# Two transformer blocks on eight cores: the masks' load split off, one VectorE sum put ahead of the tables, four engine orders laid out anew

## The diff under test

The masks leave the tables' load and become a load of their own (256 of the 1,024 columns, 128 KB), issued behind the values' weights; GpSimd's cast of the masks waits for that load. VectorE's first sum of squares (`a.red.0.0`) stands ahead of the first table beat (`w.tab.0`), and `w.tab.1` stands ahead of the first rotary product. The lists of TensorE, VectorE, ScalarE and GpSimd are laid out anew with the same beats, the 14 `warm` beats included. Among the moves: `w.split_up.7` and `w.split_up.0`, which stood around `b.fw_unit`, come behind `a.nrm.0.1`; `w.split_up.4` comes behind `b.nrm.1.0`; the second half of the experts' second weights (`w.load_w2.1`) is loaded behind `a.cm.0` and no longer in the first block; at the end `a.attend_out` comes behind `a.out.7`.

The head of the four lists, the other moved beats that are named, and all of the code that is not a list (runs of unmoved or reordered list entries left out as "..."):

```diff
 TURNS = {
     "PE": """
-        b.warm.0 a.turn_x b.warm.1 b.warm.2 a.qk.0.0.1 a.qk.0.0.0 b.warm.3 a.qk.0.1.0 b.turn_x b.warm.4 b.warm.5 a.qk.0.1.1 b.warm.6 b.qk.0.0.1 b.warm.7
-        b.warm.8 a.v.0.0 b.warm.9 b.qk.0.0.0 b.warm.10 b.warm.11 b.fw_q a.turn_c.0.0.0 a.turn_s.0.0.0 a.v.0.1 b.warm.12 a.turn_c.0.0.1 b.warm.13
+        b.warm.0 b.warm.1 a.turn_x b.warm.2 b.warm.3 a.qk.0.0.1 a.qk.0.0.0 a.qk.0.1.0 b.warm.4 b.warm.5 b.warm.6 b.turn_x b.warm.7 b.warm.8 a.qk.0.1.1
+        b.qk.0.0.1 b.warm.9 b.warm.10 b.warm.11 b.warm.12 b.warm.13 b.qk.0.1.0 b.qk.0.0.0 a.v.0.0 b.fw_q a.v.0.1 a.turn_c.0.0.0 a.turn_s.0.0.0 a.turn_c.0.0.1
...
-        b.attend a.attend b.out.6 a.attend_out a.out.7 b.attend_out b.out.7
+        b.up.6.0 a.up.7.1 a.out.6 a.turn_w.0 b.up.6.1 b.out.5 a.turn_w.1 b.up.7.0 b.up.7.1 a.attend b.turn_w.0 a.up.7.0 b.turn_w.1 b.out.6 b.attend a.out.7
+        a.attend_out b.attend_out b.out.7
     """,
     "DVE": """
-        a.momx a.xn a.hxb b.momx b.xn w.tab.0 a.red.0.0 b.hxb a.cos.0.0.0 w.tab.1 a.sin.0.0.0 a.cos.0.1.0 a.red.0.1 a.unit.0.0 a.sin.0.1.0 a.unit.0.1
-        a.cos.0.0.1 a.cos.0.1.1 a.sin.0.1.1 a.sin.0.0.1 b.red.0.0 b.fw_norm a.max.0.0.0 b.cos.0.0.0 b.unit.0.0 b.sin.0.0.0 a.max.0.1.1 b.sin.0.0.1 b.cos.0.0.1
-        a.max.0.0.1 b.red.0.1 b.cos.0.1.0 b.sin.0.1.0 a.max.0.1.0 a.scale.0.0.1 a.scale.0.0.0 a.scale.0.1.1 b.unit.0.1 b.max.0.0.1 b.cos.0.1.1 a.scale.0.1.0
-        b.sin.0.1.1 b.max.0.0.0 w.split_up.7 b.fw_unit b.max.0.1.0 w.split_up.0 b.scale.0.0.0 b.scale.0.0.1 a.h2.0.0 b.max.0.1.1 a.lnm.0.0 a.h2.0.1
+        a.momx a.xn a.hxb b.momx b.xn a.red.0.0 w.tab.0 b.hxb w.tab.1 a.cos.0.0.0 a.sin.0.0.0 a.red.0.1 a.unit.0.0 a.cos.0.1.0 a.cos.0.0.1 a.sin.0.1.0
+        a.unit.0.1 a.sin.0.0.1 a.cos.0.1.1 b.red.0.0 b.fw_norm a.max.0.0.1 a.sin.0.1.1 b.sin.0.0.0 b.cos.0.0.0 a.max.0.0.0 b.unit.0.0 b.red.0.1 b.cos.0.1.0
+        a.max.0.1.1 b.sin.0.1.0 b.cos.0.0.1 b.sin.0.0.1 a.scale.0.0.1 a.max.0.1.0 a.scale.0.0.0 b.unit.0.1 b.max.0.0.1 b.cos.0.1.1 b.sin.0.1.1 a.scale.0.1.0
+        a.scale.0.1.1 b.max.0.0.0 b.fw_unit b.max.0.1.0 b.scale.0.0.1 b.scale.0.0.0 a.h2.0.0 b.max.0.1.1 a.lnm.0.0 a.h2.0.1 b.scale.0.1.0 a.lnm.0.1 a.nrm.0.0
+        b.scale.0.1.1 a.nrm.0.1 w.split_up.0 b.h2.0.0 a.fw_act.0 b.lnm.0.0 w.split_up.5 w.split_up.1 a.res.0 b.fw_act.0 w.split_up.6 b.nrm.0.0 w.split_up.7
...
     "Activation": """
-        a.hx a.sq.0.0.1 a.xt a.sq.0.0.0 b.hx b.xt a.sq.0.1.1 a.sq.0.1.0 a.rs.0.0 b.sq.0.0.1 a.v.0.0 a.rs.0.1 b.fw_sq a.tq.0.0.0 a.v.0.1 b.sq.0.0.0 a.tq.0.0.1
+        a.hx a.sq.0.0.1 a.xt a.sq.0.0.0 b.hx a.rs.0.0 a.sq.0.1.1 b.xt a.sq.0.1.0 a.rs.0.1 a.v.0.0 b.sq.0.0.1 b.sq.0.0.0 a.v.0.1 b.fw_sq a.tq.0.0.1 a.tq.0.0.0
...
     "Pool": """
-        a.rsx b.rsx w.bqs w.band a.lnr.0.0 a.lnr.0.1 b.lnr.0.0 w.load_w2.0 b.lnr.0.1 a.lnr.1.0 w.load_w2.1 a.lnr.1.1 b.lnr.1.0 b.lnr.1.1 a.rsy.0 a.rsy.1
-        b.rsy.0 b.rsy.1 b.cm.0 a.cm.0 a.cm.1 b.cm.1
+        a.rsx b.rsx w.bqs w.band a.lnr.0.0 a.lnr.0.1 b.lnr.0.0 b.lnr.0.1 w.load_w2.0 a.lnr.1.0 a.lnr.1.1 b.lnr.1.0 b.lnr.1.1 a.rsy.0 a.rsy.1 b.rsy.0 b.rsy.1
+        a.cm.0 w.load_w2.1 a.cm.1 b.cm.1 b.cm.0
     """,
 }
@@ -288,7 +288,7 @@
         EXPERT_OUT, MISC = 2, 3
 
 
-        load_names = "ident tables fast small wq0 wk0 wv0 vmix0 vmix1 wqkv1 wo w1 w2 m_w1 m_w1_hi m_w2_0 m_w2_1 m_b2".split()
+        load_names = "ident tables band fast small wq0 wk0 wv0 vmix0 vmix1 wqkv1 wo w1 w2 m_w1 m_w1_hi m_w2_0 m_w2_1 m_b2".split()
         x_loaded = [sem(f"x{s}_loaded") for s in range(SLOTS)]
         loaded = {n: sem(f"{n}_loaded") for n in load_names}
         stored = sem("stored")
@@ -354,8 +354,10 @@
             load("wk0", wqkv0[:, INNER:2 * INNER], w["wqkv"][0][:, INNER:2 * INNER])
             sp.dma_start(x0[:, TILES:2 * TILES], xv[1]).then_inc(x_loaded[1], 16)
             load("wq0", wqkv0[:, 0:INNER], w["wqkv"][0][:, 0:INNER])
-            load("tables", tables[:], w["tables"])
+            rotary = sum(TABLE_COLS.values()) - TABLE_COLS["band"]
+            load("tables", tables[:, 0:rotary], w["tables"][:, 0:rotary])
             load("wv0", wqkv0[:, 2 * INNER:], w["wqkv"][0][:, 2 * INNER:])
+            load("band", tables[:, rotary:], w["tables"][:, rotary:])
             load("fast", fast[:], w["fast"])
             load("small", small[:], w["small"])
             load("wo", wo[:], w["wo"].rearrange("l (j p) n -> p l j n", p=P))
@@ -419,7 +421,7 @@
                     pool.wait_ge(*after("DVE", s, "momy", a))
                     root(rstd[:, j:j + 1], meanvar[:, j, 1:2], 1e-5, ALU.add).then_inc(*done("Pool", s))
                 if name == "band":
-                    pool.wait_ge(loaded["tables"], 16)
+                    pool.wait_ge(loaded["band"], 16)
                     nc.gpsimd.tensor_copy(bandb[:].rearrange("p t n -> p (t n)"), table["band"]).then_inc(*done("Pool", s))
                     nc.gpsimd.dma_start(m_w1_hi[:], w["m_w1"]).then_inc(loaded["m_w1_hi"], 16)
                 if name == "bqs":
```

More of the change, by code:

```diff
@@ L53 @@
     "PE": """
-        b.warm.0 a.turn_x b.warm.1 b.warm.2 a.qk.0.0.1 a.qk.0.0.0 b.warm.3 a.qk.0.1.0 b.turn_x b.warm.4 b.warm.5 a.qk.0.1.1 b.warm.6 b.qk.0.0.1 b.warm.7
-        b.warm.8 a.v.0.0 b.warm.9 b.qk.0.0.0 b.warm.10 b.warm.11 b.fw_q a.turn_c.0.0.0 a.turn_s.0.0.0 a.v.0.1 b.warm.12 a.turn_c.0.0.1 b.warm.13
-        a.turn_c.0.1.1 a.turn_c.0.1.0 a.turn_s.0.1.1 a.turn_s.0.1.0 a.turn_s.0.0.1 b.qk.0.1.0 a.sim.0.0 a.sim.0.1 b.qk.0.1.1 b.v.0.0 b.turn_c.0.0.1
-        b.turn_s.0.0.1 b.turn_c.0.0.0 b.turn_s.0.0.0 b.v.0.1 b.sim.0.0 a.turn_p.0.0.0 a.turn_p.0.1.1 a.turn_p.0.0.1 b.turn_c.0.1.0 b.turn_s.0.1.0 a.pv.0.0
@@ L58 @@
[L58 to L73, removed]
@@ L74 @@
-        b.attend a.attend b.out.6 a.attend_out a.out.7 b.attend_out b.out.7
+        b.warm.0 b.warm.1 a.turn_x b.warm.2 b.warm.3 a.qk.0.0.1 a.qk.0.0.0 a.qk.0.1.0 b.warm.4 b.warm.5 b.warm.6 b.turn_x b.warm.7 b.warm.8 a.qk.0.1.1
+        b.qk.0.0.1 b.warm.9 b.warm.10 b.warm.11 b.warm.12 b.warm.13 b.qk.0.1.0 b.qk.0.0.0 a.v.0.0 b.fw_q a.v.0.1 a.turn_c.0.0.0 a.turn_s.0.0.0 a.turn_c.0.0.1
+        a.turn_c.0.1.0 a.turn_s.0.0.1 a.turn_c.0.1.1 a.turn_s.0.1.0 a.sim.0.0 b.qk.0.1.1 a.turn_s.0.1.1 b.v.0.0 a.sim.0.1 b.turn_c.0.0.0 b.turn_s.0.0.0
@@ new lines @@
+        b.v.0.1 b.turn_c.0.0.1 b.turn_s.0.0.1 a.turn_p.0.0.1 b.sim.0.0 a.turn_p.0.0.0 b.turn_c.0.1.0 b.turn_s.0.1.0 a.pv.0.0 b.turn_c.0.1.1 b.turn_s.0.1.1
+        a.turn_p.0.1.1 a.turn_p.0.1.0 b.sim.0.1 a.pv.0.1 a.fw_turn.0 a.wo.0.0 b.turn_p.0.0.1 a.wo.0.1 a.ln.0.0 b.turn_p.0.0.0 a.fw_up.0 a.ln.0.1 b.fw_turn.0
+        b.pv.0.0 b.turn_p.0.1.0 a.hn.0.0 b.wo.0.0 a.hn.0.1 b.turn_p.0.1.1 a.gate.0.0.2 b.ln.0.0 b.fw_up.0 a.fw_down.0 a.gate.0.1.0 a.gate.0.1.2 a.gate.0.1.1
+        a.gate.0.0.0 a.gate.0.0.1 b.pv.0.1 b.hn.0.0 b.fw_down.0 a.down.0.0.2 a.down.0.0.0 a.down.0.0.1 b.wo.0.1 a.down.0.1.2 a.down.0.1.0 b.gate.0.0.0
@@ new lines @@
+        a.down.0.1.1 b.gate.0.0.1 b.gate.0.0.2 a.qk.1.0.0 b.ln.0.1 a.qk.1.0.1 a.qk.1.1.0 b.down.0.0.2 b.down.0.0.0 b.down.0.0.1 a.qk.1.1.1 b.qk.1.0.0 b.hn.0.1
+        a.v.1.0 b.qk.1.0.1 a.turn_c.1.0.0 b.gate.0.1.2 b.gate.0.1.0 b.gate.0.1.1 a.v.1.1 a.turn_s.1.0.0 a.turn_c.1.0.1 a.turn_s.1.0.1 a.turn_c.1.1.0
+        a.turn_s.1.1.0 a.sim.1.0 b.down.0.1.2 a.turn_c.1.1.1 a.turn_s.1.1.1 b.down.0.1.0 b.down.0.1.1 a.sim.1.1 b.qk.1.1.0 b.qk.1.1.1 b.v.1.0 b.turn_c.1.0.0
+        a.turn_p.1.0.1 a.turn_p.1.0.0 b.turn_c.1.0.1 b.turn_s.1.0.0 b.turn_s.1.0.1 a.pv.1.0 b.sim.1.0 a.turn_p.1.1.1 b.v.1.1 a.wo.1.0 b.turn_c.1.1.0
@@ new lines @@
+        b.turn_s.1.1.0 a.turn_p.1.1.0 a.fw_turn.1 b.turn_c.1.1.1 b.turn_s.1.1.1 a.pv.1.1 a.ln.1.0 b.sim.1.1 b.turn_p.1.0.1 a.hn.1.0 a.wo.1.1 a.gate.1.0.2
+        b.turn_p.1.0.0 a.fw_up.1 a.gate.1.0.0 a.ln.1.1 b.pv.1.0 a.gate.1.0.1 b.wo.1.0 a.hn.1.1 b.turn_p.1.1.1 b.turn_p.1.1.0 b.ln.1.0 a.gate.1.1.2 b.fw_turn.1
+        a.fw_down.1 b.pv.1.1 a.gate.1.1.0 a.gate.1.1.1 a.down.1.0.2 b.wo.1.1 a.down.1.0.0 a.down.1.1.2 a.down.1.0.1 a.down.1.1.0 a.down.1.1.1 b.ln.1.1
+        b.fw_up.1 b.hn.1.0 a.x1.0 a.x1.1 b.gate.1.0.0 b.gate.1.0.2 b.gate.1.0.1 b.hn.1.1 b.fw_down.1 a.y.0 b.gate.1.1.2 a.y.1 b.down.1.0.2 b.gate.1.1.0
@@ new lines @@
+        b.gate.1.1.1 a.project a.project_v a.project_g b.down.1.1.2 b.down.1.0.0 b.down.1.0.1 a.scores.0 b.down.1.1.0 b.down.1.1.1 a.scores.1 b.x1.0 a.up.0.0
+        a.up.0.1 b.x1.1 a.turn_comb a.up.1.0 a.expert_bias b.y.0 a.up.1.1 b.y.1 a.out.0 a.up.2.1 b.project_g b.project a.up.2.0 a.out.1 a.up.3.0 b.project_v
+        b.scores.1 b.scores.0 a.up.3.1 b.turn_comb b.up.0.1 b.up.0.0 a.out.2 b.up.1.0 b.up.1.1 a.up.4.0 b.out.0 a.up.4.1 b.expert_bias b.up.2.0 b.up.2.1
+        a.out.3 b.out.1 a.up.5.1 a.up.5.0 b.up.3.1 a.out.4 b.out.2 b.up.4.1 b.up.3.0 a.up.6.1 a.up.6.0 b.up.4.0 b.out.3 b.up.5.0 b.up.5.1 b.out.4 a.out.5
@@ L79 @@
-        a.max.0.0.1 b.red.0.1 b.cos.0.1.0 b.sin.0.1.0 a.max.0.1.0 a.scale.0.0.1 a.scale.0.0.0 a.scale.0.1.1 b.unit.0.1 b.max.0.0.1 b.cos.0.1.1 a.scale.0.1.0
```

(19 more changed lines are left out.)

20 lines of the change are left out of this document (13 added, 7 removed).

## The program it belongs to

```python
xn = layernorm(x)
# block 0: the query path of a fast-weight attention, plus two local-attention layers
x = x + L0_attn(xn) + L0_ffn(xn)
#   L0_ffn, twice (DEPTH = 2):
#     h = shift_token(x); q, k, v = split(h @ wqkv)          # 8 heads of 64
#     q, k = l2norm(q) * q_scale, l2norm(k) * k_scale
#     q, k = rotary_xpos(q, k)                               # cos and sin tables, one pair for q, one for k
#     o = softmax(mask(8 * q @ k.T)) @ v                     # window of 64 and the one before: band masks
#     x = x + o @ wo
#     h = layernorm(shift_token(x)) * lg + lb
#     a, g = split(h @ w1 + b1); x = x + (a * gelu(g)) @ w2 + b2
xn = layernorm(x)
# block 1: attention (full, compressed and top-64 softmaxes) and 8 experts of width 512, top 2
x = x + L1_attn(xn) + L1_ffn(xn)
```

## Baseline

| | before |
|---|---|
| time, median of 3 | 191.66 us (191.37 to 191.71) |
| time of the profiled execution | 191.57 us |
| its span (slowest core; all 188.6 to 189.7) | 189.7 us |
| TensorE matmul busy | 177.4 us (94%) |
| VectorE busy | 159.8 us (84%) |
| ScalarE busy | 128.3 us (68%) |
| GpSimd busy | 17.9 us (9%) |
| chain that ended last, by engine | TensorE 56%, VectorE 25%, issue 8%, DMA 4%, ScalarE 4% |
| granted TensorE clock | 1.00 in all slices |

### Profiler output for the unedited kernel

How to read it: one execution, slowest core, us unless ns; L and a number is a source line. 1 busy time by engine, 2 the same in 40 slices (tenths; PEclk the granted TensorE clock), 3 DMA queues, 4 the chain that set the end, 5 groups by cost and what they waited for, 6 DMA issues and landing times.

```text
span 189.7 us, 4581 instructions; the slowest of 8 cores (188.6 to 189.7 us)
## 1 busy us (share of the span) xinstructions
PE 177.4 (94%) x1578; PEld 149.6 (79%) x1578; DVE 159.8 (84%) x515; ACT 128.3 (68%) x383; POOL 17.9 (9%) x45
## 2 busy tenths in 40 slices
...
DMA packets 5397, 12.84 MB, mean 68 GB/s; under 512 B 461, under 2 KB 3327, under 8 KB 4863
## 3 DMA queue, kind: packets, MB, share of 16 engines
...
## 4 chain that ended last, share of the span: by engine, by line
PE 56%; DVE 25%; issue 8%; DMA 4%; ACT 4%; SPq 1%; POOL 0%; DVEq 0%; ACTq 0%
PE ps L916 49%; DMA tables<-in_tables 4%; PE ps L919 3%; DVE ssq L744 3%; DVE bufA L619 3%; PE ps L923 3%; DVE qk_sum L713 2%; DVE bufC L619 2%; DVE bufB L619 2%; DVE m_w_lo L619 1%; DVE tables L619 1%; ACT bufB L524 1%; DVE hT L782 1%; ACT qkT L517 1%; DVE stats L645 1%
## 5 line engine op out<-in xcount | busy, mean ns | idle before, releaser
L578 ACT ACTIVATE qkT<-ps,small 128x256 f32<-128x256 f32 x64 | 25.7, 478 | 14.1 <-PE ps L916 14.1
L916 PE MATMUL ps<-m_w,qkT 128*128 128x128 f32 x256 | 30.9, 275 | 0.0
L524 ACT ACTIVATE bufB<-ps,ssq 128x128 f32<-128x128 f32 x64 | 28.8, 473 | 1.9 <-DVE ssq L745 1.7
L916 PEld LDWEIGHTS ps<-m_w,qkT 128*128 128x128 f32 x256 | 29.9, 192 | 0.1
L916 PE MATMUL ps<-wqkv,hT 128*128 128x512 f32 x48 | 24.8, 612 | 3.8 <-DVE bufA L619 2.4
L916 PE MATMUL ps<-x_hi,m_w_hi 128*128 128x256 f32 x64 | 19.5, 305 | 0.0
L916 PE MATMUL ps<-x_hi,m_w_lo 128*128 128x256 f32 x64 | 17.9, 280 | 0.0
L916 PE MATMUL ps<-x_lo,m_w_hi 128*128 128x256 f32 x64 | 17.9, 280 | 0.0
L916 PEld LDWEIGHTS ps<-wqkv,hT 128*128 128x128 f32 x48 | 7.5, 190 | 8.4 <-issue 4.2
L916 PE MATMUL ps<-hnT,w 128*128 128x128 f32 (+1 forms) x96 | 13.8, 280 | 0.2 <-ACT hnT L539 0.2
L524 ACT ACTIVATION_READ_ACCUMULATOR bufB<-ps,ssq 128x1 f32 x64 | 13.9, 218 | 0.0
...
## 6 DMA issues: line engine op xcount, KB each, us to landing
...
```

The source lines that it names most:

```text
L524: last = nc.scalar.activation(bufB[:, j, heads_of(h)].rearrange("p a b -> p (a b)")[:, i * P:(i + 1) * P], bank[:, 2 * t + h, i * P:(i + 1 ...
L578: last = nc.scalar.activation(hbuf[:, s, a % 2, 2 * t + i, :], bank[:, 1 - t, S * i:S * (i + 1)], ACT.Relu, bias=m_b1[:, a, 2 * t + i:2 * ...
L916: return nc.tensor.matmul(out, a, b, start=start, stop=stop, skip_group_check=shared)
```

## A guess before measuring

VectorE was taken to set the pace until about 45 us, with TensorE nearly full from then on. Gains of 0.3 and 0.5 us gave 0.8 us less, from 191.66 to 190.9 us, range 189.8 to 192.1 us.

## Timing with the edit

The edit hardly moved the run time (+0.25%).

The changed kernel takes 191.78 us against 191.44 us (medians over the 20 runs of each kernel). The ratio is 1.0025, 95% interval 1.0014 to 1.0036: slower by 0.25%, about 0.5 us. The prediction was 190.9 us and faster. Each experiment is compared with the kernel before as it ran beside it: 191.27 us beside the first four, 191.17 us beside the next two, 191.14 us beside the last two.

A forecast was written before the change was run, and what follows sets the result against it.

The forecast's parts named there:

- Step 1: At VectorE's first table beat: the sum put ahead fills the 0.48 us wait for the tables' load; 0.3 us less.
- Step 2: Around the fast-weight unit, from 43.87 us: two weight splits of 0.61 us each move behind tile a's layernorm; 0.5 us less.
- The rival that I named: After 50 us: new TensorE and ScalarE lists block ready beats, three 0.48 us gaps, 193.1 us; chance of slower 0.20.

The follow-up runs named there:

- the first four: Against the kernel before: split load and sum ahead alone 1.0010; new lists, old load 1.0037; new load and lists to 47 us only 1.0021; new lists behind only 0.9999.
- the next two: Kernel before with two splits moved to about 53 us: 191.19 us; with new lists behind 47 us and three splits taken behind 99 us: 191.47 us.
- the last two: Changed kernel with two swaps of VectorE's list undone: 191.48 us; kernel before with one product added at 13.3 us: 191.85 us.

## Looking back

### Why the prediction was wrong

**The outcome and its cause.** The kernel became 0.25% slower (191.44 to 191.78 us), where I had forecast 0.8 us less. The time lies inside the range that I gave, but neither of the two gains that I had added up came, and the cost was not in my sum. The loss is made in the first 47 us: with the new load and lists up to 47 us and the old lists behind, the kernel took 191.78 us (ratio 1.0021, 1.0009 to 1.0034, against the kernel before as it ran beside it, 191.27 us), and with the old ones up to 47 us and the new lists behind, 191.34 us (0.9999, 0.9983 to 1.0016). The engine that carries it is VectorE. From 13 to 45 us it waits for nothing longer than 0.15 us, on any core of any profile, and its delay reaches the end in full: one product of 0.61 us added at 13 us made the kernel before 0.67 us slower (1.0035, 1.0021 to 1.0049). And the new order makes VectorE late. From the end of the last beat in front of the reordered ones (a beat is one engine's step of one tile in its list; this one, `b.xn`, normalises sequence b and ends at 10.2 us) to a maximum at 44 us, by when both orders have done the same VectorE work, four kernels with the old order took 33.13 to 33.39 us and three with the new order 33.52 to 33.81 us, means over the cores. That is 0.40 us on average, against a loss of 0.5 us. By these traces about half of it comes from the sum of squares put ahead, which now waits for ScalarE's square on every core, and half from places behind it.

**Step 1, the sum ahead of the tables (forecast 0.3 us less; the step failed).** VectorE's first sum of squares was put ahead of the table beat, which had waited for its load. I read a gap of 0.48 us for the tables on the slowest core and took it that the sum would fill it. Two things were wrong. First, the gap was that core's: over the eight cores of the same profile VectorE's table beat started 0.18 us behind the beat ahead of it, and on three cores with no wait at all. Second, the sum has an input of its own that comes no earlier, ScalarE's square of q: it ended at 10.39 us as a mean over the cores, and the table beat had started at 10.41 us. On all eight cores of the changed kernel the sum starts 0.03 us after that square ends (10.58 and 10.61 us as means). The square hangs on the queries' weights and a product of TensorE, so on cores where those weights land late the sum starts 0.9 us behind the beat ahead of it. Where no load is late, the sum put ahead still starts 0.14 us behind that beat, while the table beat had started 0.09 us before that beat's end. With the load split and the sum put ahead, all else as before, the kernel took 191.39 us, ratio 1.0010 (0.9996 to 1.0024): nothing won. With the table beat first again, the second table beat put back behind the first cosine product and all else as changed, the wait behind `b.xn` is gone on all cores, and that kernel stands at 1.0012 (0.9995 to 1.0028) against the kernel before, the changed one at 1.0025. So the sum put ahead exchanged a wait that only some cores had for one that every core has. That splitting the load took the tables' wait away is not shown: with one load as before and only two splits moved much later in the list, the profile has a wait for the tables on one core alone, starting 0.08 us behind the beat ahead.

**Step 2, the splits of the experts' weights out of the way (forecast 0.5 us less; the step failed).** Two VectorE operations that compute the low part of an expert's weights moved from their ends at 44.2 and 48.1 us to 60.9 and 54.9 us (means over the cores). I took TensorE's gaps from 35 to 45 us, 1.58 us on the slowest core, as what the move could win back. But these are the gaps (TensorE's timeline of the kernel before, core 3; in brackets the idle time and what ended it):

```profile
35.91 1.12 PE L916 MATMUL ps<-wqkv,hT 128*128 128x512 f32 x2 [1.10 <-DVE bufA L619]
43.21 0.66 PE L923 MATMUL ps<-ident,bufA 128*128 128x128 f32 x4 [0.42 <-DVE bufA L619]
44.54 0.60 PE L916 MATMUL ps<-bandb,identb 128*128 128x512 bf16 x2 [0.24 <-ACT qkT L517]
```

The first two, 0.91 us of the first inside the stretch and 0.42 us, ended with rotary products of VectorE at 35.86 and 43.16 us, and the third with a ScalarE copy of what the second product had made. The first split began at 43.87 us, behind both products, so moving the splits could touch none of the gaps. What did come earlier, the fast-weight unit, gave TensorE other work from 45 to 50 us, and the gaps came back from 50 to 60 us (1.07 us instead of 0.55). With these two splits moved and nothing else the kernel took 191.19 us, ratio 1.0004 (0.9993 to 1.0014).

**The premise under both, that a gap of TensorE is what can be won or lost.** It does not hold behind 50 us. With the old lists up to 47 us and the new ones behind, TensorE's gaps from 60 to 100 us were 1.51 us instead of 0.95 us, means over the cores, and the ratio was 0.9999 (0.9983 to 1.0016).

**The rival that I named** had the slowness come from gaps in TensorE's full stretch behind 50 us. That it might get slower was right, the place was not: the new lists behind 47 us cost nothing by themselves.

**What was not seen.** The rest of the new order up to 44 us adds about as much as the sum put ahead. Where the first row maximum now follows the fast-weight norm, which ends 0.4 us earlier, it starts 0.11 us behind it, where it had followed at once; and where the second table beat stands directly ahead of the first product that reads tables, that product starts 0.03 us behind it, where the next product had started 0.08 us before its end. From 13.5 to 44 us the profiles of the new order take 0.15 to 0.22 us more than the kernel before. The later values' product of TensorE (18.4 against 16.9 us) and one later copy of ScalarE (24.8 against 21.0 us) look far worse in the timeline, and show in no VectorE wait over 0.15 us from 13 to 45 us.

**Behind 50 us VectorE does not set the pace alone.** VectorE had hardly a wait from 13 to 100 us, and I took from this in an experiment that work taken from it would pay until there. Three splits (1.83 us) taken out at 57 to 61 us won less than 0.1 us by 97 us; VectorE waited 1.3 us for a GELU instead. From 80 to 100 us TensorE, VectorE and ScalarE of the kernel before are each busy 94 to 97% of the time:

```profile
80.00:90.00 10.00, 9.59 (x82) 6.34 (x80) 9.64 (x25) 9.34 (x33) 0.00 (x0) 1.00 0.09 20
90.00:100.00 10.00, 9.86 (x130) 7.44 (x131) 9.54 (x24) 9.46 (x32) 0.57 (x2) 1.00 0.07 17
```

(Columns: TensorE's matmuls, its weight loads, VectorE, ScalarE, GpSimd, each us busy; clock, DMA share, GB/s.) Which chain binds there stays open. I had also called TensorE "nearly full" from 45 us on. The Trainium skill, "Perfetto Trace Analysis", section "Identifying the Most-Contended Engine", warns that TensorE's matmul busy share is no measure of how near it is to its limit, and points to the share of the weight loads (and to the work done against the peak) instead. By the first of these rows that share is 6.34 of 10 us beside a matmul share of 9.59; from 45 to 60 us it is higher, 4.22 of 5 and 8.56 of 10 us. So the matmul share alone did not bear my words out.

**What stays open.** How the loss divides between the sum put ahead and the rest of the order up to 44 us: the timed intervals of the runs that part them overlap, and only the traces favour about half each (0.19 and 0.21 us of 0.40). Which of the moved entries, in the lists of TensorE and ScalarE too, stand behind the second half was not tried one by one.
